# The attention stage's round loop, unrolled 19 times or run as a hardware loop over pairs of rounds

**Profiler page.** How to read it: one execution, slowest core, us unless ns; L and a number is a source line. 1 busy time by engine, 2 the same in 40 slices (tenths; PEclk the granted TensorE clock), 3 DMA queues, 4 the chain that set the end, 5 groups by cost and what they waited for, 6 DMA issues and landing times. The chain is left out here.

```text
span 802.4 us, 21146 instructions
## 1 busy us (share of the span) xinstructions
PE 597.5 (74%) x7096; PEld 478.3 (60%) x7097; DVE 466.1 (58%) x1207; ACT 341.9 (43%) x734; POOL 436.4 (54%) x576
## 2 busy tenths in 40 slices
PE   6335777777787787767775201999999999999991
PEld 4223555555566565555554200889989889988771
DVE  1126677767876777776652212366666667665752
ACT  1013455444444544424432100656555556555550
POOL 4023456766766677646655321056656666666663
PEclk9767787888877877886776655899999999999996
DMA  6233323434343234333211029122223332223211
GB/s 205 74 86 88 93 76 94 114 112 116 114 117 96 74 109 120 113 105 86 76 51 36 26 66 298 28 41 48 48 39 52 53 52 41 35 41 49 41 22 20
DMA packets 77165, 63.27 MB, mean 79 GB/s; under 512 B 38949, under 2 KB 72182, under 8 KB 76694
## 3 DMA queue, kind: packets, MB, share of 16 engines
q1 hardware_dynamic: 59862, 44.00, 19.6%
q0 software_dynamic: 14224, 11.95, 9.3%
q10 hardware_dynamic: 2992, 6.17, 2.3%
HBM read 36.28 MB, written 17.54 MB: 67 GB/s over the span
## 5 line engine op out<-in xcount | busy, mean ns | idle before, releaser
L1064 PE MATMUL HP<-xh,W1H 128*128 128x256 f16 (+1 forms) x464 | 119.9, 261 | 1.5 <-DVE xl L1215 0.8
L1065 PE MATMUL HP<-xl,W1H 128*128 128x256 f16 (+1 forms) x464 | 118.9, 259 | 0.0
L1066 PE MATMUL HP<-xh,W1L 128*128 128x256 f16 (+1 forms) x464 | 118.9, 258 | 0.0
L378 POOL DMA_INDIRECT slots<-XR,slotu x64 | 78.4, 1226 | 68.5 <-DVE slotu L646 47.6
L1079 PE MATMUL OP<-W2H,hh 128*128 x392 | 106.8, 273 | 0.0
L1081 PE MATMUL OP<-W2H,hl 128*128 x392 | 106.8, 273 | 0.0
L1080 PE MATMUL OP<-W2L,hh 128*128 x392 | 106.8, 273 | 0.0
L1123 ACT ACTIVATE hf<-HP,b1s 128x256 f32<-128x256 f32 (+1 forms) x232 | 88.3, 431 | 23.2 <-PE HP L1066 23.2
L1304 POOL TENSOR_TENSOR xb<-X,b2s 128x512 f32<-128x512 f32 (+1 forms) x29 | 30.2, 1041 | 124.5 <-DVE r L1234 99.4
L1226 DVE TENSOR_TENSOR hl<-hf,hh 128x512 f16<-128x512 f32 (+1 forms) x116 | 72.5, 634 | 28.4 <-ACT hh L1133 28.4
L1316 POOL DMA_INDIRECT out<-y,du x49 | 80.9, 1651 | 14.0 <-issue 12.0
(11 more groups left out here) (196 smaller groups left out, 1550.4 us busy)
## 6 DMA issues: line engine op xcount, KB each, us to landing
stg<-in_w SPq DMA_DIRECT2D x32, 512.0 KB, 4.9
X<-slots SPq DMA_DIRECT2D x20, 258.0 KB, 2.8
QA<-qkh SPq DMA_DIRECT2D x64, 41.2 KB
KA<-qkh SPq DMA_DIRECT2D x64, 41.2 KB
out<-HR SPq DMA_DIRECT2D x16, 128.0 KB
W2L<-in_patch_t SPq DMA_DIRECT2D x6, 288.0 KB, 8.8
H<-in_txt SPq DMA_DIRECT2D x16, 91.0 KB
HR<-in_txt SPq DMA_DIRECT2D x16, 91.0 KB
```

Of the source, the lines that this page charges most:

```text
L378: nc.gpsimd.indirect_dma_start(out=a["slots"], out_offset=bass.IndirectOffsetOnAxis(ap=slotu[0:n, half, c:c + 1], axis=0), in_=XR[0:n, hal ...
L1064: mm(out, wh, xh[:, par, k, 0:n], start=(k == 0), stop=False)
L1065: mm(out, wh, xl[:, par, k, 0:n], start=False, stop=False)
L1066: ins = mm(out, wl, xh[:, par, k, 0:n], start=False, stop=(k == KD - 1))
```

**Timings so far.**

| what | before |
|---|---|
| time, median of 3 | 804.51 us (804.1 to 804.91) |
| the profiled execution | 804.1 us, span 802.4 us |
| instructions in the trace | 21146 |
| busy: TensorE / VectorE / ScalarE / GpSimd | 597.5 / 466.1 / 341.9 / 436.4 us |
| mean granted TensorE clock | 0.835 of full speed |
| instruction queues q8, q14 | 0.88 MB, 0.27 MB |
| attention rounds in steady state | 23.2 to 23.3 us each |
| expert stage | from about 480 us to the end |

**Computes.**

```
h = concat(cls, patchify(x) @ W + b)          # 16 x 37 x 256
h = concat(h, txt)                            # 16 x 165 x 256
h = h + attention(layernorm(h))               # 16 heads of 16, rotary, causal
h = h + moe(layernorm(h))                     # 8 experts, top 2, d_ff 1024, gelu
# moe: gates = softmax(top2(x @ router)); per expert
#   res = x + gelu(x @ w1 + b1) @ w2 + b2
#   y  += gate * (layernorm(res) * gamma + beta)
```

**Patch.** Rounds 0 to 2 and 15 to 18 stay unrolled. Rounds 3 to 14 become a hardware loop of six iterations with two rounds each, on every engine. Inside it b is a register expression; the buffer parity stays a constant. Some values are put in registers ahead of the waits that use them.

```diff
         def rounds(eng, one):
 
-            for b in range(NB + 3):
+            for b in range(3):
+                one(b, b % 2)
+            with eng.Fori(0, (NB - 4) // 2) as g:
+                one(g * 2 + 3, 1)
+                one(g * 2 + 4, 0)
+            for b in range(NB - 1, NB + 3):
                 one(b, b % 2)
...
             def spread(b, par):
+                turned = 8 * (b - 1)
+                if not isinstance(b, int):
+                    turned = sp.to_reg(turned)
                 sp.wait_ge(s["hi_ok"], b + 1)
-                await_(sp, "st_ps", 8 * (b - 1))
+                await_(sp, "st_ps", turned)
...
-                    await_(sp, "x2_ok", b - 2)
-                    await_(sp, "h2_out", 32 * (b - 2))
+                    normed, stored = b - 2, 32 * (b - 2)
+                    if not isinstance(b, int):
+                        normed, stored = sp.to_reg(normed), sp.to_reg(stored)
+                    await_(sp, "x2_ok", normed)
+                    await_(sp, "h2_out", stored)
                     load_rows(HR, b - 2, s["hr_in"])
...
             def gates(b):
 
+                gone = 64 * b
+                if not isinstance(b, int):
+                    gone = pool.to_reg(gone)
                 wait_apart(pool, s["ed_ok"], b + 1, s["cleared"])
-                await_(pool, "scattered", 64 * b)
+                await_(pool, "scattered", gone)
```

**Outcome.** Run time went up by 0.77%.

The kernel took 810.96 us (median of 6 runs, 807.65 to 812.45) against 804.31 us before (median of 6, 803.79 to 806.28): a ratio of 1.0077, 95% interval 1.0054 to 1.0100. It is slower by about 6.6 us. The profiled execution took 807.35 us, which is its fastest; its span is 805.4 us against 802.4 us.

What follows compares the result with a forecast made beforehand. The prediction took a ring of waits between engines, with no single engine full, to bound the attention rounds. It summed 804.5 + 5 (jumps) + 3 (register work) - 1 (pauses) to about 811.5 us, range 798 to 827 us.

Steps and rivals of the forecast that it cites:

- What bounds the stage: Attention loop: no single engine fills a 23.2 to 23.3 us round; engines waiting for each other in a ring set it.
- A jump costs 0.8 us in each of six iterations: Attention loop: each jump back adds 0.8 us, since little queued work hides it; 5 us over six iterations.
- three pauses: Expert stage: pauses of 0.8 us on average, placed around the ends of its existing loop; source of the jump price.
- a single pause of 0.2 us: Inside the expert stage's loop: TensorE's only pause for nothing visible, read as jumps being hidden when the queue is full.
- Register work shows with 0.25 us a round: Attention loop: register work ahead of some 35 TensorE waits per round shows 0.25 us a round, 3 us in 12 rounds.
- Some irregular pauses go with the straight code: Late in the straight code: part of a few irregular pauses may go with the loop, about 1 us less on average.
- the 5.9 us pause: Late in the straight code: TensorE's 5.9 us pause beside 5.8 us on GpSimd, among the irregular pauses that may partly go.
- The way to the other side, near 797 us: Whole kernel: repeated code loses the 5.9 us stall and some 3 us pauses, jumps hide; near 797 us; faster had 0.22.

**Why the prediction was right, and which steps were wrong.**

The forecast was 811.5 us with a range of 798 to 827 us, and 0.66 for slower. It was 810.96 us against 804.31 us. The direction and the size came out, the account behind them only in part: the largest term of the sum was wrong, and the largest cost had no term.

- **What bounds the stage: right.** The forecast said that no engine fills a round and that a ring of waits sets it. Three steps on that ring that grew by 0.06 to 0.08 us made undisturbed rounds 0.21 to 0.22 us longer, while with the loop in TensorE's program alone they stayed at 23.0 us.
- **A jump costs 0.8 us in each of six iterations, 5 us in all: wrong.** At a jump TensorE's next matmul starts 0.14 us after the last one, in place of 0.03 us, with no idle time, and the step of VectorE across the jump is 1.14 us with and without it. The price was read from three pauses that the forecast put around the ends of the expert stage's loop. They are far from them: one is at 501 us and two are after 750 us, while that loop runs from about 542 to 673 us. Its two jumps are near 585 and 629 us, and there the forecast had the right row, a single pause of 0.2 us, but took it not to hold for the ring. A jump can be costly, but in another kernel: with four rounds in an iteration TensorE stood for 3.6 and 3.5 us at the jumps, and that kernel took 815.2 us.
- **What stood in its place: the low clock of TensorE. This is the main cause.** The forecast has no term for it. In the changed kernel's trace the granted clock falls to 1.2 GHz during the projection of q and k, which the ring waits for, in four of the ten rounds 4 to 13, and each such round takes 24.45 us in place of 23.25 us: 4 x 1.2 = 4.8 us of the 6.64 us that these ten rounds lost (231.01 to 237.65 us). It was tested by keeping TensorE busy with matmuls that compute nothing in the wait ahead of that projection, in the loop's rounds alone: the clock stayed at 2.4 GHz in the projection in all ten rounds, the ten rounds took 232.54 us, and the kernel's ratio to before fell from 1.0077 (1.0054 to 1.0100) to 1.0037 (1.0021 to 1.0053). The time did not fall by all that the rounds gained, since the round in which the loop is entered took 25.72 us in place of 23.26 us. That two different costs came to nearly the same sum is luck.
- **Register work shows with 0.25 us a round, 3 us in all: near in size, wrong in place.** The forecast put it on TensorE. Undisturbed rounds grew from 23.03 to 23.25 us, 0.2 us each; in the ten rounds, what the low clock leaves of the loss is 1.8 us. With the loop in TensorE's program alone they stay at 23.0 us; with the loop in all programs but TensorE's they take 23.25 us. The steps that grew are those of ScalarE and VectorE. That it is register work is shown for one piece and inferred for the rest: a register instruction between a wait and the instruction it releases, 0.08 us on the step from GpSimd's norm to ScalarE's normalized rows, gone when the value is computed earlier.
- **Some irregular pauses go with the straight code, 1 us less: wrong.** The round with the 5.9 us pause takes 28.51 us before and 28.44 us after, and 28.4 to 29.4 us in every variant. GpSimd's pause ahead of a scatter in it is 5.5 us with the loop and 5.8 us without. So the loop doesn't remove it; what causes it stays open.
- **The way to the other side, near 797 us,** needed hidden jumps and vanished pauses. The jumps were hidden; the pauses stayed.

What stays open: the changed kernel's profiled execution was its fastest, and outside the ten rounds it was 3.6 us quicker than before (3.0 us more span against 6.64 us more in the rounds). The traces of the variants don't repeat that, and the slower executions of the changed kernel have no trace. Nor is it settled what decides in which round the clock falls, or how the added delays bring it on. The wait ahead of the projection was 1.95 or 1.96 us in the rounds of the changed kernel in which it fell. But before the change it did not fall in round 11, with a wait of 2.00 us, and with the loop in TensorE's program alone it fell in rounds 11 and 12 and not in rounds 7 and 8, with a wait of 1.88 us in each. There is one trace of each kernel.

**What to carry to other kernels.**

When several engines hand work round in a ring, a delay of tenths of a microsecond can be paid in every round, and after such a change TensorE's clock can be low in the very stretch that the ring waits for: compare the granted clock of the same matmuls before and after, not its mean. Extra matmuls in the wait ahead of that stretch kept the clock up here. In a loop, a wait value computed ahead of the first of two waits took 0.08 us off that step, but the kernel was no faster for it: look for what else on the ring moves. Check the jump by its own row in the trace, and the length of TensorE's body: with two rounds 0.14 us passed at the jump, with four 3.5 us and more.

**What was not expected of the hardware.**

- The jump's price is far from even. With about 1,100 matmuls and weight loads in TensorE's body 0.14 us passed at it, with about 2,200 it was 3.6 and 3.5 us of idle time, and the instruction queues moved 1.19 MB in place of 0.72 MB.
- Fewer jumps were therefore worse: 815.2 us with three iterations, 811.0 us with six.
- Twelve matmuls that compute nothing, 0.9 us of extra work in each round of the loop, made those rounds faster: 232.5 us in place of 237.7 us for ten.
